# Gated attention of a six-stage decoder kernel: from a loop over groups to a written-out pipeline, with row-tiled products

## The chip, the cores and the metric

The kernel runs on one core of a Trainium2 chip. The metric is the device time of one execution in microseconds (us), given as the median of several runs. "Faster" and "slower" mean less and more of it.

## What is computed

The program is a two-layer decoder on `x` of 4 batches by 512 positions by 256 features. Six stages run one after the other, each reading and rewriting `x` in SBUF: gated attention, context attention, experts, self-attention, cross-attention, quantized feed-forward. Only the first is changed. Its reference, cut to what matters (16 query heads, 4 key heads, head size 64; x is layer-normed first, and the result is added to x):

```python
qkv = silu(conv4(concat([x @ Wq, x @ Wk, x @ Wv])))      # causal, 4 taps per channel
g = -exp(A_log) * softplus(x @ Wa + dt_bias)             # log decay per head and position
alpha, beta = sigmoid(x @ Walpha), sigmoid(x @ Wb)
v = v * beta; k = k / (norm(k) + 1e-6); q = q / 8
def step(Hkk, Hkv, q, k, v, g):
    Hkk = exp(g) * Hkk + outer(k, k); Hkv = exp(g) * Hkv + outer(k, v)
    xq = q
    for _ in range(2): xq = q - 0.25 * xq @ Hkk
    return xq @ Hkv
o = o * alpha; o = o * rsqrt(mean(o * o) + 1e-6) * norm_w
return o.reshape(B, T, 1024) @ Wo
```

## The kernel before, in words

The stage works on 16 groups, one for each of 4 batches and 4 key heads; a group holds the 4 query heads of one key head and 512 positions, cut into 4 chunks of 128. Inside a chunk the recurrence is written as masked products with a decay matrix `Dm`; between chunks it goes through states `Hb`.

For each group TensorE runs `attend(n)`, then the projection of the next group (`project`, L356), then `out(n)`. In `attend`:

- transposes of k and v (L364, L366); decays: the gates `g` are summed up along the positions by fp32 matmuls with a triangle of ones, once into `Ed` (start decays, L373), once for each head into `Dm` (L383 and L387, on a bf16 mask that is multiplied with the identity), and once into the bias `negG` (L377);
- transposes of the normed keys (L393) and the states (L399);
- three rounds r = 0, 1, 2. Each has a weights product W (L411: keys `kTn` against queries `X`, in halves cc = 0, 1 of two chunks each), a multiplication with `Dm` on VectorE (L598), and a second product: Y (L424 from inside the chunk, L428 from the state) in rounds 0 and 1, O (L435, L440) in round 2. From Y VectorE makes the next `X1` (L601) and its decayed copy `Xs` (L607).

Two heads q = 0, 1 share the 128 partitions of `X`. In W each is multiplied with its own copy of the keys, of which the other half is zero, so that every matmul is 128 rows deep.

After the rounds VectorE gates O (L614), sums the squares (L621), scales (L625), copies the transposes of L450 (L632), and adds the product with `Wo` (L457) to x (L640). Between these it runs the convolution of the next group (L507, L510: 16 passes of 512 columns). ScalarE does silu, exp, norms and some copies; GpSimd does nothing in this stage.

The order is that of the program: every engine has its instructions in one queue, in nested hardware loops (`Fori`) with running semaphore counts. TensorE's queue holds a group's work strictly in sequence, except that L356 of group n + 1 stands ahead of `out(n)`. There are no due times or costs. All 8 PSUM banks are assigned by hand: 0 to 3 for projection and W, 4 and 5 for transposes and Y, 6 and 7 for decays, states, O and the output. SyncE loads `w`, `taps` and `wo` anew for every group.

```python
mm = pe.matmul(pair(cc)[:, q, c % 2], kTn[:, q, c, :], X[:, c],          # L411
               start=True, stop=True)
pe.matmul(pair(cc)[:, q, c, i, :], bc(g[:, 2 * cc + c, 2 * i + q:2 * i + q + 1], [P, P]),
          k.tri[:], start=False, stop=c == 1 and i == 1)                 # L387
```

Of the kernel before, what the change touches and what calls it, by code (L numbers as in the profile page):

```python
# [24 lines left out]
P = 128  # L25
# [13 lines left out]
CW = G4 * HK + 3 * HK  # L39
# [211 lines left out]
def gated_attention(nc, k, d):  # L251
    ctx = ExitStack()
    with ctx:
        sb, ps, sem = tools(nc, ctx, "ga")
        xn, xT = sb("xn", [P, NT, D]), sb("xT", [P, KD, NT * P])
        w = sb("w", [P, KD, CW])
        wsm = sb("wsm", [P, KD, SMALL])
        taps = sb("taps", [P, 4, KW])
        rows = sb("rows", [P, 2 * HQ])
        wo = sb("wo", [P, 2, D])  # L260
        wos = sb("wos", [P, 2, D])
        normw = sb("normw", [P, 1])
# [36 lines left out]
        s_w, s_t, s_wo, s_nw = (sem(x) for x in ("w", "taps", "wo", "normw"))
        s_proj, s_small, s_conv, s_smallc, s_az, s_es, s_l1 = (  # L300
            sem(x) for x in ("proj", "small", "conv", "smallc", "az", "es", "l1"))
        s_g, s_G, s_Gc, s_E, s_Ee, s_D, s_De = (sem(x) for x in ("g", "G", "Gc", "E", "Ee", "D", "De"))
        s_silu, s_kvt, s_ssk, s_nk, s_kn, s_v, s_kT, s_kTc = (
            sem(x) for x in ("silu", "kvt", "ssk", "nk", "kn", "v", "kT", "kTc"))
        s_KVw, s_st, s_H, s_W, s_Wm, s_Y, s_X, s_Xs = (
            sem(x) for x in ("KVw", "st", "H", "W", "Wm", "Y", "X", "Xs"))
        s_O, s_o, s_sq, s_ss, s_ro, s_on, s_oT, s_oTc, s_out, s_x = (
            sem(x) for x in ("O", "o", "sq", "ss", "ro", "on", "oT", "oTc", "out", "x"))
# [9 lines left out]
        def pair(cc):

            return bank[:, 2 * cc:2 * cc + 2, :].rearrange("p q (c i t) -> p q c i t", c=2, i=2)  # L320

        def Y(cc):
            return bank[:, 4 + cc, :].rearrange("p (c i t) -> p c i t", c=2, i=2)

        O = bank[:, 6:8, :].rearrange("p a (c i q f) -> p (a c) i q f", c=2, i=2, q=2)

        with nc.Block() as block:
            @block.sync
            def _(sp):
                sp.dma_start(normw[:], d["ga_normw"]).then_inc(s_nw, 16)  # L330
                sp.dma_start(rows[:], d["ga_rows"]).then_inc(s_nw, 16)
                sp.dma_start(wsm[:], d["ga_small"].rearrange("(h p) n -> p h n", p=P)).then_inc(s_nw, 16)
                with sp.Fori(0, B) as b:
                    with sp.Fori(0, HKV) as j:
                        n = b * HKV + j
# [9 lines left out]
            def _(pe):  # L345
                pe.sem_inc(s_proj, PRIMED)
                pe.wait_ge(s_nw, 48)

                def project(n, b):


# [2700 lines left out]
```

## Time and profile before

| | |
|---|---|
| Median of 3 runs | 3333.77 us (3330.25 to 3335.84) |
| The profiled execution, its own time | 3334.34 us |
| Its span, first to last instruction | 3332.6 us |
| Mean granted TensorE clock | 0.919 of full speed |
| Gated attention: first load to last addition to x | 14.0 to 924.0 us of the span |

In a profile PE is TensorE's matmuls, PEld its weight loads, DVE VectorE, ACT ScalarE, POOL GpSimd, SP the queue that issues transfers. L411 is line 411 of the kernel. An fp32 matmul shows as two records. Where a view merges instructions, "x16" counts records and the second figure is the stretch from the first's start to the last's end. "idle before" is the time in which the engine stood still ahead of these instructions, with what ended it.

### The profile page before, as it was taken

The numbers are of one execution on the slowest core, as the hardware profiler recorded it, in microseconds if no ns is written. First come the engines' busy times: TensorE is split into PE (matmuls) and PEld (weight loads), VectorE is DVE, ScalarE is ACT, GpSimd is POOL, SyncE is SP. The second block draws the span as 40 slices with busy tenths as digits, with TensorE's granted clock in tenths as the row PEclk, the third lists the DMA queues.
The fourth block names the chain that finished last, engine by engine and source line by source line (L and its number), as shares of the span: only waits on it lengthen the run. The fifth ranks groups of instructions, "written<-read, shape, count | busy, mean of one in ns | idle before, by whom it ended". The sixth has DMA issues, their size and how long they took to land. (4 is left out here: it accounts for less than half of the span.)

```text
span 3332.6 us, 41212 instructions
## 1 busy us (share of the span) xinstructions
PE 2773.2 (83%) x14956; PEld 1616.4 (49%) x14956; DVE 1924.4 (58%) x3722; ACT 1241.0 (37%) x2050; POOL 423.5 (13%) x234
## 2 busy tenths in 40 slices
PE   5888888898879669993577787689999999999968
PEld 4666666666646558882233332233333343343336
DVE  5666666667634411114466554667767767777485
ACT  2232323323223112221143344156656656656620
POOL 0000000000011221111333111532023005000000
PEclk8999999999979689996688888799999999999989
DMA  1000000000020555552121121522224113212000
GB/s 44 15 12 14 12 14 12 18 9 18 0 87 1 128 187 183 187 164 80 48 67 27 48 66 43 148 65 78 42 41 116 37 40 94 72 30 49 1 27 26
DMA packets 158517, 195.71 MB, mean 59 GB/s; under 512 B 21341, under 2 KB 138729, under 8 KB 158377
## 3 DMA queue, kind: packets, MB, share of 16 engines
q1 hardware_dynamic: 154632, 183.57, 20.6%
q0 software_dynamic: 3744, 10.26, 0.8%
q8 instruction: 89, 1.46, 0.2%
q14 instruction: 52, 0.42, 0.0%
HBM read 140.36 MB, written 53.43 MB: 58 GB/s over the span
## 5 line engine op out<-in xcount | busy, mean ns | idle before, releaser
L2807 DVE TENSOR_REDUCE xa_part<-xa_bank 128x1 f32<-128x400 f32 (+5 forms) x1280 | 630.3, 551 | 206.5 <-PE xa_bank L2644 150.6
L2893 ACT ACTIVATE xa_pr<-xa_bank 128x1024 f32<-128x1024 f32 (+4 forms) x544 | 494.8, 947 | 316.6 <-PE xa_bank L2705 206.2
L2644 PE MATMUL xa_bank<-xa_con_k,xa_con_q 96*128 96x400 bf16 (+1 forms) x1024 | 299.3, 342 | 14.6 <-DMA xa_con_k<-con_k_parts 2.3
L2705 PE MATMUL xa_bank<-xa_con_q,xa_con_k 99*128 99x512 bf16 (+1 forms) x832 | 245.9, 381 | 7.3 <-ACT xa_pr L2893 7.0
L2644 PEld LDWEIGHTS xa_bank<-xa_con_k,xa_con_q 96*128 96x128 bf16 x1024 | 88.9, 97 | 307.5 <-DVE xa_part L2807 193.3
L2728 PE MATMUL xa_bank<-xa_pr,xa_con_V 128*32 128x512 f32 (+1 forms) x1664 | 224.7, 609 | 0.6 <-ACT xa_pr L2893 0.6
L1471 ACT ACTIVATE ex_hT<-ex_bank,ex_b 128x256 f32<-128x256 f32 x184 | 77.3, 471 | 306.0 <-PE ex_bank L1313 306.0
L1810 DVE TENSOR_REDUCE sa_at_part<-sa_bank 128x1 f32<-128x512 f32 x256 | 158.8, 682 | 48.7 <-PE sa_bank L1665 48.6
L1903 ACT ACTIVATE sa_at_pr<-sa_bank 128x1024 f32<-128x1024 f32 x128 | 125.4, 1024 | 136.2 <-PE sa_bank L1696 135.8
L411 PE MATMUL ga_bank<-ga_X,ga_kTn 128*128 128x256 f32 x768 | 175.3, 381 | 0.0
L1313 PE MATMUL ex_bank<-ex_xgT,ex_W 128*128 128x256 f32 x736 | 165.2, 383 | 0.9 <-DVE ex_xgT L1411 0.9
L1327 PE MATMUL ex_bank<-ex_W,ex_hT 128*128 128x256 f32 x736 | 162.7, 379 | 0.0
L411 PEld LDWEIGHTS ga_bank<-ga_X,ga_kTn 128*128 128x128 f32 x768 | 142.2, 190 | 23.5 <-issue 5.8
L1313 PEld LDWEIGHTS ex_bank<-ex_xgT,ex_W 128*128 128x128 f32 x736 | 141.6, 193 | 20.9 <-issue 1.2
L733 ACT ACTIVATE ga_sq<-ga_o 128x1024 f32<-128x1024 f32 x16 | 16.9, 1057 | 349.5 <-DVE ga_o L614 349.5
L1327 PEld LDWEIGHTS ex_bank<-ex_W,ex_hT 128*128 128x128 f32 x736 | 138.1, 190 | 17.9
L1665 PE MATMUL sa_bank<-sa_sa_k,sa_sa_q 96*128 96x512 bf16 x256 | 105.1, 453 | 40.8 <-DMA sa_sa_k<-sa_k_parts 23.2
L598 DVE TENSOR_TENSOR ga_Wm<-ga_bank,ga_Dm 128x1024 f32<-128x1024 f32 x96 | 117.6, 1225 | 35.9 <-PE ga_bank L411 34.1
L843 POOL TENSOR_TENSOR ca_prod<-ca_xn,ca_ub 128x1024 f32<-128x1024 f32 x4 | 9.4, 2352 | 1010.1 <-DVE ca_qb L1024 922.0
L510 DVE SCALAR_TENSOR_TENSOR ga_cv<-ga_bank,ga_taps,ga_cv 128x511 f32<-128x511 f32 (+2 forms) x192 | 134.0, 738 | 1.8
L356 PE MATMUL ga_bank<-ga_xT,ga_w 128*128 (+3 forms) x256 | 120.7, 613 | 0.9 <-DVE ga_small L522 0.9
L2705 PEld LDWEIGHTS xa_bank<-xa_con_q,xa_con_k 99*128 99x128 bf16 (+1 forms) x832 | 77.8, 100 | 83.4 <-ACT xa_pr L2893 23.9
(413 smaller groups left out, 4680.7 us busy)
## 6 DMA issues: line engine op xcount, KB each, us to landing
ex_W<-in_ex_w SPq DMA_DIRECT2D x46, 1024.0 KB, 5.5
con_k_parts<-xa_parts SPq DMA_DIRECT2D x24, 400.2 KB
xa_con_k<-con_k_parts SPq DMA_DIRECT2D x16, 600.4 KB, 8.1
ga_w<-in_ga_w SPq DMA_DIRECT2D x16, 448.0 KB
xa_con_k<-con_k_parts SPq DMA_DIRECT2D x16, 400.2 KB, 9.7
sa_q_parts<-sa_parts SPq DMA_DIRECT2D x48, 128.0 KB
sa_sa_q<-sa_q_parts SPq DMA_DIRECT2D x16, 384.0 KB, 3.9
own_q_parts<-xa_parts SPq DMA_DIRECT2D x48, 128.0 KB
```

Of the source, the lines that this page charges most:

```text
L356: mm = pe.matmul(bank[0:M, m, :], w[:, h, m * P:m * P + M], xT[:, h, bass.ds(b * T, T)], start=h == 0, stop=h == KD - 1)
L411: mm = pe.matmul(pair(cc)[:, q, c % 2], kTn[:, q, c, :], X[:, c], start=True, stop=True)
L510: ins = dve.scalar_tensor_tensor(cv[0:M, m, lag:], bank[0:M, m, 0:T - lag], taps[0:M, m, KW - 1 - lag:KW - lag], cv[0:M, m, lag:], ALU.mul ...
L1313: mm = pe.matmul(bank[:, f // 2, (f % 2) * GT:(f % 2 + 1) * GT], W1[u][:, h, f * P:(f + 1) * P], xgT[v][:, h, :], start=h == 0, stop=h == ...
L1327: mm = pe.matmul(bank[:, 4 + v, s * D:(s + 1) * D], hT[v][:, f, s * P:(s + 1) * P], W2[u][:, f, :], start=f == 0, stop=f == FT - 1)
L1810: dve.reduce_max(self.part[:, t, h, chunk:chunk + 1], self.bank[:, 4 + side % self.SIDES, 0:N], axis=AX).then_inc(self.side_free, 1)
L1903: act.activation(self.pr[0:kn, pair % self.PROBS, :, 0:hi - lo], self.bank[0:kn, r:r + 2, 0:hi - lo], ACT.Exp, scale=self.SCALE).then_inc( ...
L2644: mm = pe.matmul(dst[:, 0:N], kind.q[u][0:Heads.ROWS, h, t * P:(t + 1) * P], kind.k[u][0:Heads.ROWS, h, at:at + N], start=True, stop=True)
L2705: mm = pe.matmul(self.bank[0:kn, 2 * (pair % 2) + a, 0:hi - lo], kind.k[u][0:Heads.FULL, 2 * pp + a, at:at + kn], kind.q[u][0:Heads.FULL, ...
L2728: mm = pe.matmul(self.bank[h * SH:(h + 1) * SH, 7, lo:hi], kind.V[0:kn, kt, 4 * g + h, :], self.pr[0:kn, (pair + h // 2) % 4, h % 2, 0:hi ...
L2807: dve.reduce_max(self.part[:, t, h, chunk:chunk + 1], src[:, 0:N], axis=AX).then_inc(free, 1)
L2893: act.activation(self.pr[0:kn, pair % 4, :, 0:hi - lo], self.bank[0:kn, r:r + 2, 0:hi - lo], ACT.Exp, scale=self.SCALE).then_inc(self.weig ...
```

## The change

The stage becomes a class `Gated`, whose engines run written-out queues without loops over 16 groups.

- A group's three rounds are twelve steps, `STEPS`: W(0,0), W(0,1), Y(0,0), Y(0,1), W(1,0), ... W(2,1), O(2,0), O(2,1). After each step TensorE does side jobs of neighbour groups: the projection P of group n + 2 (three jobs of 512 columns instead of four, since k and v now share one), the decays D (4), E (2), transposes kvT, kT and states st (2) of group n + 1, and the transposes oT (2) and products Wo (2) of group n - 1.
- All side jobs share two PSUM banks, 6 and 7, in turn: a job waits until the job two before it has been copied out. W keeps banks 0 to 3, Y and O use 4 and 5.
- W is row-tiled: keys and queries of each head are read from their own 64 partitions, without zero padding.
- The gates are summed up once, before the groups, for a batch's 16 heads (`Gf`). GpSimd splits the sums into three bf16 parts (`Grow`, 96 rows). D and E are then one bf16 matmul each that picks a head's row, D on top of the mask.
- Of the convolution two of three jobs go to ScalarE (copy out of PSUM) and GpSimd (4 products, 3 additions, 512 columns each); the third stays on VectorE (4 passes). GpSimd also takes `KVw` (before L577), the first `Xs` (L582, L583), the scaling `on` (L625) and `wo` times `norm_w` (L569, now once). The copy of oT goes to ScalarE. `KKV`, `Dm`, `Ed`, `X0`, `Xs`, `kTn`, `Hb` get two buffers.
- `w`, `taps` and `wo` of all heads are loaded once.

```diff
-CW = G4 * HK + 3 * HK
+CW = G4 * HK + 2 * HK
+class Gated:
+    RING = 2
+    def plan(self):
+        self.start = self.enter(self.of("P", 0, 3) + self.of("D", 0, 4) + self.of("E", 0, 2) + self.of("kvT", 0, 1)
+                                + self.of("kT", 0, 1) + self.of("P", 1, 3) + self.of("st", 0, 2))
+        for n in range(self.GROUPS):
+            at = [[] for _ in self.STEPS]
+            if n + 2 < self.GROUPS:
+                for s, job in zip((0, 1, 2), self.of("P", n + 2, 3)):
+            if n + 1 < self.GROUPS:
+                for s, job in zip((3, 4, 5, 6), self.of("D", n + 1, 4)):
+                at[4] += self.of("kvT", n + 1, 1)
+                at[6] += self.of("kT", n + 1, 1)
+                for s, job in zip((7, 8), self.of("E", n + 1, 2)):
+                for s, job in zip((9, 10), self.of("st", n + 1, 2)):
+            if n:
+                for s, job in zip((7, 8, 9, 10), self.of("oT", n - 1, 2) + self.of("Wo", n - 1, 2)):
...
+        if job.turn:
+            pe.wait_ge(self.ring_free[job.bank], job.turn)
...
+        elif what == "D":
+            head = j * G4 + x
+            pe.matmul(dst, self.k.identb[:], bc(self.k.mask_kq[:].unsqueeze(1), [P, TT, P]), start=True, stop=False)
+            mm = pe.matmul(dst, bc(self.sel[:, head:head + 1], [96, P]), self.Grow[:, b, :], start=False, stop=True)
...
+            for c in range(2 * cc, 2 * cc + 2):
+                for q in range(2):
+                    half = slice(q * HK, (q + 1) * HK)
+                    mm = pe.matmul(self.pair(cc)[:, q, c % 2], self.kTn[u][half, c, :], X[half, c],
+                                   start=True, stop=True)
...
+    def vector(self, dve):
+        for n in range(self.GROUPS):
+            self.dve_weigh(dve, n, 0, 0)
+            self.dve_weigh(dve, n, 0, 1)
+            if n:
+                self.dve_sum(dve, n - 1)
+            conv = range(KW) if n + 2 <= last else ()
+            for lag in conv[:1]:
+                self.dve_convolve(dve, n + 2, lag)
+            self.dve_next(dve, n, 0, 0)
+            for lag in conv[1:2]:
+                self.dve_convolve(dve, n + 2, lag)
+            self.dve_next(dve, n, 0, 1)
+            for lag in conv[2:3]:
+                self.dve_convolve(dve, n + 2, lag)
+            self.dve_weigh(dve, n, 1, 0)
+            for lag in conv[3:]:
+                self.dve_convolve(dve, n + 2, lag)
+            self.dve_weigh(dve, n, 1, 1)
+            if n < last:
+                self.dve_keys(dve, n + 1)
+            self.dve_next(dve, n, 1, 0)
+            self.dve_next(dve, n, 1, 1)
+            self.dve_weigh(dve, n, 2, 0)
+            self.dve_weigh(dve, n, 2, 1)
+            for x in range(2):
+                if n < last:
+                    self.dve_states(dve, n + 1, x)
+                if n:
+                    self.dve_add(dve, n - 1, x)
+            self.dve_output(dve, n, 0)
+            self.dve_output(dve, n, 1)
...
+    def scalar(self, act):
+        for n in range(self.GROUPS):
+            if n:
+                self.act_square(act, n - 1)
+            if n + 2 <= last:
+                for x in range(2):
+                    self.act_project(act, n + 2, x)
+            if n < last:
+                self.act_decay(act, n + 1, 0)
+            if n:
+                self.act_root(act, n - 1)
+            if n < last:
+                self.act_decay(act, n + 1, 1)
+                self.act_norms(act, n + 1)
+                self.act_decay(act, n + 1, 2)
+                self.act_decay(act, n + 1, 3)
+                self.act_keys(act, n + 1)
+            for x in range(2):
+                if n < last:
+                    self.act_start_decay(act, n + 1, x)
+                if n:
+                    self.act_output(act, n - 1, x)
+            if n + 2 <= last:
+                self.act_silu(act, n + 2)
+            if n < last:
+                self.act_states(act, n + 1)
...
+    def gpsimd(self, pool):
+        for x in range(2):
+            self.pool_convolve(pool, 0, x)
+        self.pool_rows(pool, 0)
+        self.pool_weigh(pool, 0)
+        self.pool_first(pool, 0)
+        for x in range(2):
+            self.pool_convolve(pool, 1, x)
...
+        for n in range(self.GROUPS):
+            if n:
+                self.pool_norm(pool, n - 1)
+            if n + 2 <= last:
+                self.pool_convolve(pool, n + 2, 0)
+            if n < last:
+                self.pool_weigh(pool, n + 1)
+            if n + 2 <= last:
+                self.pool_convolve(pool, n + 2, 1)
+            if n < last:
+                self.pool_first(pool, n + 1)
+            if n < B - 1:
+                self.pool_rows(pool, n + 1)
```

## Rows read from the trace of the kernel before

**Rows 1.** The page: span, and busy time of each engine.
```profile
span 3332.6 us, 41212 instructions
PE 2773.2 (83%) x14956; PEld 1616.4 (49%) x14956; DVE 1924.4 (58%) x3722; ACT 1241.0 (37%) x2050; POOL 423.5 (13%) x234
```
**Rows 2.** One line, L640: min/median/max ns, first and last start (us).
```profile
L640 DVE TENSOR_TENSOR c_x<-ga_bank,c_x x16: 1216/1225/1226, 117.5 to 922.8; 128x1024 f32 x12, 128x1024 f32<-128x1024 f32 x4
```
**Rows 3.** Busy time by stretch; then granted clock, DMA share, GB/s.
```profile
117.50:922.80 805.30, 699.31 (x3973) 510.25 (x3971) 534.93 (x827) 250.78 (x657) 0.00 (x0) 0.97 0.04 12
60.00:70.00 10.00, 7.35 (x37) 6.55 (x38) 7.49 (x12) 4.53 (x13) 0.00 (x0) 0.66 0.05 18
```
**Rows 4.** Timeline of one group, TensorE's rows: start, duration (us).
```profile
333.84 2.02 PE L373 MATMUL ga_bank<-c_tri,ga_gd 128*128 128x128 f32 x16 [0.70 <-DVE c_x L640]
...
337.47 0.38 PE L383 MATMUL ga_bank<-c_mask_kq,c_identb 128*128 128x512 bf16 x1
337.69 1.05 PE L387 MATMUL ga_bank<-c_tri,ga_g 128*128 128x128 f32 x8
...
347.23 3.72 PE L411 MATMUL ga_bank<-ga_X,ga_kTn 128*128 128x256 f32 x16
...
350.88 1.08 PE L424 MATMUL ga_bank<-ga_Wm,ga_KKV 128*64 128x256 f32 x8
...
351.89 0.71 PE L428 MATMUL ga_bank<-ga_Xs,ga_Hb 128*128 128x128 f32 x4
352.53 0.65 PE L424 MATMUL ga_bank<-ga_Wm,ga_KKV 128*64 128x256 f32 x4
...
365.90 1.00 PE L440 MATMUL ga_bank<-ga_KKV,ga_Wm 128*128 128x64 f32 x8
...
370.76 7.43 PE L356 MATMUL ga_bank<-ga_xT,ga_w 128*128 x16
...
378.02 1.04 PE L450 MATMUL ga_bank<-c_ident,ga_on 128*128 128x128 f32 x8
...
381.08 3.72 PE L457 MATMUL ga_bank<-ga_wos,ga_oT 128*128 128x256 f32 x16 [2.02 <-DVE ga_oT L632]
```
**Rows 5.** Groups of VectorE by line, 120 to 924 us.
```profile
L510 DVE SCALAR_TENSOR_TENSOR ga_cv<-ga_bank,ga_taps,ga_cv 128x511 f32<-128x511 f32 (+2 forms) x171 | 119.4, 738 | 1.5
L598 DVE TENSOR_TENSOR ga_Wm<-ga_bank,ga_Dm 128x1024 f32<-128x1024 f32 x90 | 110.2, 1225 | 33.6 <-PE ga_bank L411 31.9
L601 DVE SCALAR_TENSOR_TENSOR ga_X<-ga_bank,ga_X 128x512 f32<-128x512 f32 x60 | 41.5, 692 | 51.9 <-PE ga_bank L428 51.9
L607 DVE TENSOR_TENSOR ga_Xs<-ga_X,ga_Ed 128x256 f32<-128x256 f32 (+1 forms) x60 | 33.5, 559 | 2.0
```
**Rows 6.** Groups of ScalarE by line, 120 to 924 us.
```profile
L715 ACT ACTIVATE ga_Dm<-ga_bank,ga_negG 128x128 f32<-128x128 f32 x240 | 65.3, 383 | 9.2 <-DVE ga_negG L566 6.3 <-PE ga_bank L387 2.9
```
**Rows 7.** Groups of GpSimd by line, whole span.
```profile
L2095 POOL TENSOR_TENSOR sa_full<-sa_full,sa_parts 128x1024 f32<-128x1024 f32 x8 | 17.0, 2130 | 0.6
...
L2093 POOL TENSOR_TENSOR sa_parts<-sa_full,c_one 128x1024 bf16<-128x1024 f32 x8 | 15.1, 1892 | 63.2 <-DVE sa_full L2048 63.2
...
L843 POOL TENSOR_TENSOR ca_prod<-ca_xn,ca_ub 128x1024 f32<-128x1024 f32 x4 | 9.4, 2352 | 1010.1 <-DVE ca_qb L1024 922.0 <-DVE ca_xn L975 88.0
```
**Rows 8.** Timeline of the self-attention stage, VectorE and GpSimd.
```profile
1936.93 1.89 POOL L2093 TENSOR_TENSOR sa_parts<-sa_full,c_one 128x1024 bf16<-128x1024 f32 x1
1937.05 1.81 DVE L1823 TENSOR_TENSOR sa_at_rest<-sa_at_mx,sa_at_m 128x16 f32<-128x16 f32 x1
```
**Rows 9.** One line, L1823: min/median/max ns, first and last start (us).
```profile
L1823 DVE TENSOR_TENSOR sa_at_rest<-sa_at_mx,sa_at_m x16: 174/176/1811, 1641.9 to 2027.2; 128x16 f32<-128x16 f32 x16
```
**Rows 10.** Timeline of the start of the stage.
```profile
47.20 0.76 DVE L522 COPY ga_small<-ga_bank 128x576 f32<-128x576 f32 x1 [11.72 <-PE ga_bank L466]
...
55.97 1.40 DVE L507 TENSOR_SCALAR ga_cv<-ga_bank,ga_taps 128x512 f32<-128x512 f32 x2
...
62.38 1.12 PE L364 MATMUL ga_bank<-c_ident,ga_kT 128*128 128x128 f32 x4 [5.10 <-ACT ga_vT L692]
```

More of the change, by code:

```diff
@@ L302, in gated_attention @@
[L302 to L308, printed above, removed]
@@ L318, in pair @@
[L318 to L325, printed above, removed]
+        ga = Gated(nc, k, sb, ps, sem)
         with nc.Block() as block:
@@ L344, in _ @@
+            @block.gpsimd
+            def _(pool):
+                ga.gpsimd(pool)
             @block.tensor
             def _(pe):
-                pe.sem_inc(s_proj, PRIMED)
-                pe.wait_ge(s_nw, 48)
-                def project(n, b):
-                    pe.wait_ge(s_w, n * 16 + 16)
-                    for m in (2, 3, 0, 1):
-                        M = P if m < 3 else HK
-                        for h in range(KD):
-                            mm = pe.matmul(bank[0:M, m, :], w[:, h, m * P:m * P + M], xT[:, h, bass.ds(b * T, T)],
-                                           start=h == 0, stop=h == KD - 1)
-                        mm.then_inc(s_proj, 1)
@@ L461, in _ @@
-                for b in range(B):
-                    ln.turn(pe, b)
-                pe.wait_ge(ln.s_xT, B)
-                for t in range(NT):
-                    for h in range(KD):
-                        mm = pe.matmul(bank[:, t // 8, (t % 8) * SMALL:(t % 8 + 1) * SMALL],
-                                       xT[:, h, t * P:(t + 1) * P], wsm[:, h, :], start=h == 0, stop=h == KD - 1)
-                mm.then_inc(s_small, 1)
-                pe.wait_ge(s_smallc, 1)
-                project(0, 0)
@@ L472, in batch @@
-                def batch(b, last):
-                    with pe.Fori(0, HKV - 1) as j:
-                        n = b * HKV + j
-                        attend(n)
-                        project(n + 1, b)
-                        out(n)
-                    attend(b * HKV + (HKV - 1))
-                    if not last:
-                        project(b * HKV + HKV, b + 1)
-                    out(b * HKV + (HKV - 1))
-                with pe.Fori(0, B - 1) as b:
-                    batch(b, False)
@@ L647, in _ @@
-                ln.stats(dve)
-                ln.scale(dve)
-                for b in range(B):
-                    ln.keep(dve, b)
-                gates_of_all()
-                group_gates(0)
-                for half in range(2):
-                    for lag in range(KW):
-                        convolve(0, lag, half)
-                def batch(b, last):
-                    with dve.Fori(0, HKV - 1) as j:
-                        n = b * HKV + j
-                        attend(n)
-                        out(n, b, True)
-                    attend(b * HKV + (HKV - 1))
-                    out(b * HKV + (HKV - 1), b, not last)
@@ L752, in _ @@
-                with act.Fori(0, B - 1) as b:
-                    batch(b, False)
-                batch(B - 1, True)
+                ga.scalar(act)
 def context_attention(nc, k, d):
```

943 lines of the change are left out of this document (557 added, 386 removed).

## The prediction

> **What bounds it now.** I read the page first: TensorE is busy 83% of the span, more than any other engine [rows 1]. The stage comes next. Its 16 additions to x start from 117.5 to 922.8 us, so a group takes 805.3 / 15 = 53.7 us [rows 2]. In that stretch TensorE is busy 699 of 805 us, VectorE 535, ScalarE 251, GpSimd 0 [rows 3]: per group 46.6, 35.7, 16.7 and 0. TensorE does nearly all its work in sequence and stands idle 7 us per group at handovers, as the 2.02 us ahead of L457 [rows 4]. No engine hides the others fully, and 14 to 62.4 us is a prologue [rows 10]. Outside the stage the edit touches nothing, so the whole effect lies before 924.0 us, where L640 ends [rows 2]. My sum is made against the profiled execution's own 3334.3 us, 0.6 above the median of 3333.8. About 0.2% (7 us) is what a measurement of this kernel can tell from no change.
>
> **TensorE's work per group.** Durations are starts to next starts in rows 4, at full clock.
> - W: 16 records in 3.72 us per round, 0.2325 each, six halves of 1.86. The change runs two heads of 64 rows. The trace shows no row-tiled pair. The nearest row is the column-tiled pair of L424: 8 records pass from 350.88 to 351.89, 1.01 us, where 8 of L411 take 1.86 [rows 4]. Two tiles at once are thus seen in fp32, with columns. Bounds for a half: 0.93 (two at once) to 1.86 (one after the other), and above that if the heads also wait for each other's drain. I take 0.93, by the nearest row, plus 0.12: four L428 records behind L424 take 0.64, where L387 passes four in 0.52 [rows 4], so a change of tiling costs 0.12. W is 6 x 1.05 = 6.3, where it was 11.1.
> - Y: 1.65 for the first half (350.88 to 352.53 [rows 4]), 2.4 for the second (one chunk more with a state); two rounds 8.2. O: 365.90 to 370.76, 4.9. Both unchanged.
> - P: 12 records where there were 16 in 7.43: 5.6.
> - D: now L383 and eight L387, 0.22 + 1.05 = 1.27 less overlap, four times, 4.4. After it the mask and one bf16 matmul of 512 columns. L383 is the nearest row: 0.22 to the next start, 0.38 alone. So D costs 0.45 (bound 0.76), four times 1.8. E: 2.02 becomes 2 x 0.25 = 0.5.
> - kvT, kT 0.6 each (half of L450's 8 records), st 1.8, oT 1.1, Wo 3.7, as now.
>
> Sum: 6.3 + 8.2 + 4.9 + 5.6 + 1.8 + 0.5 + 1.2 + 1.8 + 4.8 = 35.1 us.
>
> The page TensorEngine Tiling (Array Packing) of the Trainium skill, section Tiling Modes, says that a change of tiling mode drains TensorE. The trace agrees (0.12 above). By that rule, counted at both ends of each W, a group would take 0.7 us more and the total 11 us more.
>
> **The other engines per group.** VectorE [rows 5]: six L598 at 1.22, four L601 at 0.69, four L607 (0.56), one convolution job of four passes at 0.74 instead of 16, one sum 1.2, and eight or nine more passes of 128 to 512 columns (keys 1.5, states 1.8, output and addition 2.8): 22.6. ScalarE: 16 L715 of 0.27 apiece when back to back (65.3 / 240) [rows 6], states 2.6, silu and two table loads 4.5, norms, squares, and seven copies: 19. GpSimd: additions of 512 columns at half of L2095, 1.07; products with a broadcast operand at half of L2093, 0.95 [rows 7]. 8 products and 6 additions are 14.0; `KVw` 3.4, `Xs` 1.6 and `on` 2.2 by L843's 2.3 ns per column [rows 7]. 21.2 in all, up to 24.5 if every operation goes at L843's rate. So TensorE stays the fullest engine, and the question is which waits are left.
>
> **The walk through a group.** T = 0 is the start of W(0,0); handovers at 0.15 us are my estimate. W(0,0) to 1.05, P0 2.9, W(0,1) 3.95, P1 5.8, Y(0,0) 7.45, P2 9.3, Y(0,1) 11.75, D0 12.2, W(1,0) 13.25. The next job is D1. Its bank is P2's, and that is free only after the fourth convolution pass on VectorE. VectorE's queue from P2's end: pass 1 to 10.15, X1 and Xs to 11.3, pass 2 to 12.05, X1 and Xs to 13.4, pass 3 to 14.1, L598's successor for W(1,0) to 15.3, pass 4 to 16.0. **First new stall: D1 starts at 16.15, 2.9 us late**, and behind it stand kvT and W(1,1). kvT ends 17.2, W(1,1) 18.25, D2 18.7, Y(1,0) 20.35. D3 needs kvT's bank: ScalarE's norms reach 19.4, VectorE's multiplication for W(1,1) 19.65, its key passes 21.15. **Second stall: D3 starts at 21.3, 0.95 late.** kT 22.35, Y(1,1) 24.7, E0 and oT0 25.5, W(2,0) 26.55, E1 and oT1 27.3, W(2,1) 28.35, st0 29.55, Wo0 31.4, O(2,0) 33.7, st1 34.3, Wo1 36.2, O(2,1) 38.85. I find no third wait in that tail: each bank is copied out 1 us or more before it is wanted. Pace: 35.1 + 2.9 + 0.95 = 38.95 us.
>
> GpSimd beside it: the scaling can start at 14.1 (ScalarE forms the root after D0's exp), 16.3, convolution 23.3, `KVw` 26.7 (first chunks 25.6, wanted at 28.35), second convolution 33.7, `Xs` 35.3. Then silu and a table load on ScalarE to 36.3 and the first state copy 37.2, wanted by the next Y(0,0) at 44.65. The slack of this chain is 7.4 us. Where it runs out, it paces the stage.
>
> **Start and end.** The gates were done at 55.97 [rows 10]; two larger memsets add 1.4. Now they must also pass a matmul, a copy, and GpSimd's split, which stands behind two convolutions of 7.0 (raw at 52.5: to 66.5) and takes 6.1: 72.6. The four exps of D follow (78.0), Ed, silu with two table loads (83.7), norms, keys and kT (87.3), P of group 1, st: W(0,0) near 97 to 99. Then ScalarE sits in silu(1) until GpSimd's convolution of group 1 ends (106) plus 3, so P0's bank is late and P2 starts at 109.4: as if the group had started at 102. Group 0 lacks oT and Wo (4.8): 34.1. Thirteen groups at 38.95 are 506.4. Group 14 has no P and no first stall: 30.4. Group 15 has only rounds, oT and Wo: 26. Output, root, scaling, transposes, Wo and the last addition: 12. Sum 102 + 34.1 + 506.4 + 30.4 + 26 + 12 = 710.9. The clock was 0.97 of full speed over the groups [rows 3]; 35.1 us of work at 0.97 is 1.1 more, fifteen times 16. The stage ends at 727 instead of 924, 197 less. Loads are fewer and hidden, as now; fetching written-out code is costed at nothing because the later stages are written out too and TensorE is 83% busy [rows 1]. **3334 - 197 = 3137 us.**
>
> **Rivals.**
> 1. *The W halves don't overlap: the tiling doesn't do what it says.* A half stays at 1.86. For: no row shows row tiles. Against: L424's pairs. The walk then gives D1 17.9 (stall 2.2) and a pace of 43.1: fifteen times 4.2 is 63 us, 3200. With extra drains 3220. Chance 0.20.
> 2. *GpSimd paces it.* For: VectorE's 16-column L1823 takes 0.176 as a rule but 1.81 where GpSimd runs L2093 from 1936.93 to 1938.82 [rows 8, 9]: it ends as that one ends. Such an operation, with two operands in SBUF, is L607's successor, four per group. Two of the four fall at 11 and 13 us, where GpSimd is idle in my walk, so I cost them at nothing; if GpSimd is late they meet, up to 1 us each, on the chain that frees D1's bank. GpSimd 24.5 instead of 21.2 and four blockings of 0.7 make 6.1 of the 7.4 us slack; 5 us beyond the slack makes the pace 44: 3137 + 75 = 3212. Chance 0.17. The SBUF — State Buffer page of the Trainium skill, section SBUF: two separate sides, says the same: VectorE and GpSimd share a port pair by an exclusive lock, and the loser waits for the whole instruction. The trace agrees with its 1.81 us.
> 3. *Better than the walk.* Column pairs pass at 0.2153 per step, start-up overlaps more, the clock stays full: 37 us per group, 3137 - 16 - 30 = about 3090. Chance 0.10.
> 4. *Slower than before: the clock.* TensorE stood idle 5.1 us before L364 and the granted clock over 60 to 70 us was 0.66 [rows 3, 10]. The new stalls come every group, in short pieces between guarded jobs. If the clock fell for long, the work of 35.1 would grow; the stage loses its gain at a pace of 40 + 197 / 15 = 53, a mean clock of 35.1 / 49 = 0.71. At 0.66 it is 57 per group, 3390. Against: 7 us idle of 54 left it at 0.97, the new share is 4 of 39. Chance 0.03.
>
> The forecast keeps 0.50. The range runs from the better case to rival 2 with some room, 3085 to 3225. Every case but the fourth is faster by over 0.2%; a gain that just vanishes I give 0.01: faster 0.96, same 0.01, slower 0.03.
>
> **What would show it.** Starts of the x additions 39 to 40 us apart. W records in pairs, 8 in about 0.95; if in 1.86, rival 1. D1 idle near 3 us with VectorE's last convolution pass as releaser; if Y or st waits for GpSimd or for the copies of states, rival 2. TensorE's busy time near 35 per group, GpSimd's 21. L607's successor 0.43 and 0.69; longer means blocking. The first W near 98 us. The prediction is wrong if the pace is over 45 or the first W comes after 115.

## The result, and the profile after

The changed kernel takes 3137.36 us (median of 4 runs, 3132.39 to 3144.61), where the kernel before took 3332.9 in the runs beside it: a ratio of 0.9415, 95% interval 0.9394 to 0.9435. The forecast was 3137. The total hits, but two of its parts were wrong by 7 to 9 us each, with opposite signs. Of two kernels below, e9 and e10, one run in four was slow (over 5000 us, for a reason that no trace here shows), and their medians are over the other three.

The page of the changed kernel, span and busy time of each engine (before: [rows 1]):

```profile
span 3136.4 us, 39042 instructions
PE 2609.3 (83%) x14158; PEld 1442.1 (46%) x14158; DVE 1720.0 (55%) x3351; ACT 1261.8 (40%) x2103; POOL 830.8 (26%) x622
```

TensorE lost 164 us of work, VectorE 204, and GpSimd took over 407. TensorE's share of the span is 83% in both kernels: an average over six stages says nothing of what happened in this one.

Two single lines: the sum of squares, once per group (from the third on it starts 5.3 us into the next group), and the additions to x, now 32 halves (before: [rows 2]).

```profile
L2876 DVE TENSOR_REDUCE ga_sso<-ga_xn x16: 1206/1209/1220, 152.2 to 715.8; 128x16 f32<-128x1024 f32 x16
L2892 DVE TENSOR_TENSOR c_x<-ga_bank,c_x x32: 690/692/693, 178.2 to 728.8; 128x512 f32<-128x512 f32 x32
```

The stage ends at 728.8 + 0.7 = 729.5 instead of 924.0, 194.5 earlier, and the whole kernel is 195.5 faster: the effect lies in this stage alone, as forecast. Single starts of L2876 give the **pace**. Between its third (230.69) and its thirteenth (623.85) lie ten groups of 39.3 us, where 53.7 stood before.

Busy time by stretch (columns as in [rows 3]: TensorE, weight loads, VectorE, ScalarE, GpSimd; then clock, DMA share, GB/s): the pipeline's middle, and the start up to the first W.

```profile
222.00:621.40 399.40, 365.49 (x2180) 232.01 (x2178) 229.34 (x324) 185.07 (x480) 240.58 (x228) 0.97 0.00 1
...
14.00:102.90 88.90, 48.15 (x184) 32.41 (x184) 48.46 (x112) 19.97 (x51) 39.37 (x42) 0.73 0.10 31
```

At 39.3 us a group, TensorE is busy 365.49 / 399.4 of it, 36.0 us, and idle 3.3. VectorE has 22.6, ScalarE 18.2 and GpSimd 23.7 us of work per group. So TensorE still bounds the stage, at 92% instead of 87%.

The timeline of one group, TensorE, VectorE and GpSimd (start, duration; before: [rows 4]):

```profile
397.95 0.74 DVE L2819 SCALAR_TENSOR_TENSOR ga_cv<-ga_bank,ga_taps,ga_cv 128x509 f32<-128x509 f32 x1
...
398.84 0.38 PE L2654 MATMUL ga_bank<-c_mask_kq,c_identb 128*128 128x512 bf16 x1 [2.55 <-DVE ga_cv L2819]
...
399.80 2.06 PE L2698 MATMUL ga_bank<-ga_X,ga_kTn 64*128 64x256 f32 x8
...
403.05 1.21 DVE L2828 TENSOR_SCALAR ga_nke<-ga_nk 128x4 f32<-128x4 f32 x1
...
405.68 0.38 PE L2654 MATMUL ga_bank<-c_mask_kq,c_identb 128*128 128x512 bf16 x1 [0.96 <-DVE ga_KKV L2835]
...
422.88 1.13 PE L2698 MATMUL ga_bank<-ga_X,ga_kTn 64*128 64x256 f32 x8
423.94 1.98 PE L2650 MATMUL ga_bank<-ga_xT,ga_w 128*128 128x512 f32 x4
```

Both forecast stalls are there, with the forecast releasers. L2654 is the mask with which a decay job begins. D1 waits 2.55 us for the fourth convolution pass (L2819), D3 0.96 for the keys (L2835). A W half (L2698) passes in 1.06 us, 422.88 to 423.94, for 1.05 forecast. But the W half right behind the first stall takes 2.06 us: TensorE's clock has dropped. The windows of 2 us show it:

```profile
400.00:402.00 2.00, 2.00 (x9) 1.12 (x10) 0.09 (x1) 1.94 (x13) 2.00 (x3) 0.50 0.00 0
```

A granted clock of 0.50 is 1.2 GHz of 2.4. In some groups it falls and in others not. Two groups in a row, each from its W(0,0) to the next:

```profile
422.88:461.48 38.60, 34.85 (x216) 22.29 (x215) 22.57 (x32) 17.27 (x47) 23.20 (x22) 1.00 0.01 1
461.48:501.42 39.94, 36.42 (x216) 22.90 (x215) 23.32 (x32) 18.61 (x49) 23.18 (x22) 0.96 0.00 1
```

The fall makes 1.6 us more work of the same instructions, and 1.3 of it reaches the pace. Of the thirteen groups from 145.07 to 658.55 us three keep the full clock (38.6 us), eight lose it (39.9 to 40.3), and two lose it but have no second stall (38.8): in these two VectorE's small L2828 on the way to the keys took 0.45 and 0.16 us, where in the six others from 264 to 540 us it took 0.53 to 1.21.

### The profile page after: what moved, and what is told of

Its sections match the earlier page's. It is cut to its first block and busy times, and to the rows that moved or that the text cites. A ratio compares the mean times of both kernels' runs of the same rounds, so it can differ in the third digit from the quotient of the medians.

```text
span 3136.4 us, 39042 instructions
## 1 busy us (share of the span) xinstructions
PE 2609.3 (83%) x14158; PEld 1442.1 (46%) x14158; DVE 1720.0 (55%) x3351; ACT 1261.8 (40%) x2103; POOL 830.8 (26%) x622
## 5 line engine op out<-in xcount | busy, mean ns | idle before, releaser
L2165 PE MATMUL xa_bank<-xa_con_k,xa_con_q 96*128 96x400 bf16 (+1 forms) x1024 | 300.5, 344 | 13.4 <-DMA xa_con_k<-con_k_parts 2.9
L2458 POOL TENSOR_TENSOR xa_parts<-xa_full,c_one 128x1601 bf16<-128x1601 f32 (+1 forms) x15 | 42.1, 2806 | 569.8 <-ACT xa_full L2393 450.0
L2981 ACT ACTIVATE ga_Dm<-ga_bank,ga_negG 128x128 f32<-128x128 f32 x256 | 72.9, 369 | 163.9 <-PE ga_bank L2655 163.8
L1186 PE MATMUL sa_bank<-sa_sa_k,sa_sa_q 96*128 96x512 bf16 x256 | 104.6, 451 | 40.3 <-DMA sa_sa_k<-sa_k_parts 22.4
L3146 POOL TENSOR_TENSOR ga_cv<-ga_cv,ga_lagged 128x511 f32<-128x511 f32 (+2 forms) x96 | 122.3, 1274 | 7.5
L782 POOL DMA_INDIRECT ex_parts<-ex_yo,ex_xg x46 | 44.2, 961 | 297.1 <-DVE ex_yo L944 290.1
L2698 PE MATMUL ga_bank<-ga_X,ga_kTn 64*128 64x256 f32 x768 | 118.1, 431 | 0.0
L2165 PE MATMUL xa_bank<-xa_own_k,xa_own_q 96*128 96x128 bf16 (+3 forms) x256 | 73.2, 320 | 39.0 <-DMA xa_own_k<-own_k_parts 20.0
```

The costliest lines, as they stand in the source:

```text
L2165: mm = pe.matmul(dst[:, 0:N], kind.q[u][0:Heads.ROWS, h, t * P:(t + 1) * P], kind.k[u][0:Heads.ROWS, h, at:at + N], start=True, stop=True)
L2698: mm = pe.matmul(self.pair(cc)[:, q, c % 2], self.kTn[u][half, c, :], X[half, c], start=True, stop=True)
L3146: pool.tensor_tensor(cv[:, x, lag:], cv[:, x, lag:], lagged[:, lag - 1, lag:], ALU.add)\
```

## The experiments

Twelve kernels, each a small edit of the changed kernel, except where the kernel before is named. All were timed against the kernel before.

### Row tiles taken out of the pipeline (e1_padded)

```diff
-                    half = slice(q * HK, (q + 1) * HK)
-                    mm = pe.matmul(self.pair(cc)[:, q, c % 2], self.kTn[u][half, c, :], X[half, c],
+                    mm = pe.matmul(self.pair(cc)[:, q, c % 2], self.kTn[u][:, q, c, :], X[:, c],
```

(The keys get their zero halves back, with two memsets and two copies.)

> The pipeline with the padded keys of before: every W matmul is 128 rows deep again. Forecast theory (the pace is TensorE's work plus two waits for a bank): a half of W goes from 1.06 to 1.86 us, the wait ahead of D1 shrinks from 2.55 to about 1.8, the pace goes from 39.3 to about 43.5, and the time to about 3200 us. Rival (GpSimd's chain and its shared port set the pace): TensorE has room, pace within 0.5 us of 39.3, time 3137 to 3145.

Measured: 3166.63 us, ratio 0.9498 (0.9478 to 0.9517); pace 41.0. The pipeline without row tiles already brings 166 of the 195 us. From its windows and its timeline:

```profile
180.00:620.00 440.00, 410.66 (x2292) 291.06 (x2290) 237.25 (x343) 197.47 (x514) 257.13 (x243) 1.00 0.00 1
```

```profile
411.61 0.38 PE L2657 MATMUL ga_bank<-c_mask_kq,c_identb 128*128 128x512 bf16 x1 [2.06 <-DVE ga_cv L2821]
```

A pace of 43.5 and 3200 us were expected: less than half of that step came. A half costs 1.74 us instead of 1.06, so the tiles do overlap, and rival 1 falls. But row tiles win only 41.0 - 39.3 = 1.7 us per group. TensorE is busy 410.66 / 440 x 41.0 = 38.3 us, against 34.8 in the changed kernel at full clock (e3, below): 3.5 us more work (six halves of 0.68, less 0.09 that each change into row tiles adds to the job before it). Here, though, the stall ahead of D1 is 2.06 instead of 2.55, and with it the clock stays at 1.00 (180 to 620 us). The faster W makes TensorE arrive earlier at a bank that VectorE frees no earlier: 0.6 us of the 3.5 goes into longer waits and 1.2 into a lower clock.

### Row tiles alone, in the kernel before (e2_rows_in_loop)

```diff
-    mm = pe.matmul(pair(cc)[:, q, c % 2], kTn[:, q, c, :], X[:, c],
+    half = slice(q * HK, (q + 1) * HK)
+    mm = pe.matmul(pair(cc)[:, q, c % 2], kTn[half, c, :], X[half, c],
```

> The loop kernel of before with row-tiled W alone, nothing else changed. Theory that the row tiles carry the gain: 4.8 us per group, 16 groups, 77 us: 3256 us. My theory: Y(0) of rounds 1 and 2 then starts when VectorE's multiplication of the first half ends, 2.6 instead of 3.65 us after W, and in round 0 the state copies on ScalarE end at about the old time, so only 2.4 us per group come through: about 3295 us, and VectorE shows as releaser of the Y matmuls.

Measured: 3292.14 us, ratio 0.9878 (0.9859 to 0.9897), 40 us faster. Its timeline of TensorE, and its groups of TensorE from 120 to 880 us:

```profile
339.49 2.00 PE L412 MATMUL ga_bank<-ga_X,ga_kTn 64*128 64x256 f32 x16
342.20 1.08 PE L425 MATMUL ga_bank<-ga_Wm,ga_KKV 128*64 128x256 f32 x8 [0.72 <-DVE ga_Wm L599]
```

```profile
L425 PE MATMUL ga_bank<-ga_Wm,ga_KKV 128*64 128x256 f32 x480 | 71.7, 397 | 30.8 <-DVE ga_Wm L599 30.8
L441 PE MATMUL ga_bank<-ga_KKV,ga_Wm 128*128 128x64 f32 x480 | 66.7, 267 | 10.7 <-DVE ga_Wm L599 10.7
```

A W of 16 records takes 2.00 us, where it took 3.72 [rows 4]: three times 1.72 is 5.2 per group. The padded second half had hidden the multiplication of the first. That is now the wait ahead of Y and O, 41.5 us in 760, or 2.8 per group, where the kernel before has none. The rest, 2.4 us, times 16 is 38 of the 40. In either kernel about half of what row tiles save goes to waits for VectorE and, in the pipeline, to the clock that falls behind them.

### The first stall, taken away in two ways (e3_pass_first, e4_p2_early)

e3 runs the fourth convolution pass ahead of the multiplication for W(1,0):

```diff
-            for lag in conv[2:3]:
+            for lag in conv[2:]:
                 self.dve_convolve(dve, n + 2, lag)
             self.dve_weigh(dve, n, 1, 0)
-            for lag in conv[3:]:
-                self.dve_convolve(dve, n + 2, lag)
```

e4 puts P2 right behind P1 (`zip((0, 1, 1), ...)` for `(0, 1, 2)`) and its passes ahead of the two `dve_next` of round 0, two and two.

> VectorE's fourth convolution pass ahead of its multiplication for W(1,0). Forecast theory: the wait ahead of D1 goes from 2.55 to 1.3 us; if the clock no longer falls behind it, the 0.65 us per group that this costs is gone too. Time 3120 (wait alone) to 3112 us (with the clock). Rival (GpSimd's chain): no change, 3134 to 3140.

> Job P2 right behind P1, ahead of Y(0,0), and VectorE's passes 1 and 2 ahead of X(0,0), 3 and 4 ahead of X(0,1). Forecast theory: no wait ahead of D1 is left, the clock stays full, the wait ahead of D3 stays near 1 us, pace about 36.1, time about 3095 us. Rival (GpSimd's chain): the wait reappears ahead of Y(0,0) or st with ScalarE's state copies or GpSimd's KVw as releaser, pace 38 or more, time 3120 or more.

Measured: e3 3115.44 us (0.9343, 0.9323 to 0.9364), pace 37.6; e4 3110.7 (0.9336, 0.9317 to 0.9355), pace 37.07. The windows of e3, then its timeline, then e4's:

```profile
180.00:620.00 440.00, 406.70 (x2492) 259.05 (x2490) 265.47 (x374) 209.71 (x558) 280.14 (x264) 1.00 0.00 1
```

```profile
311.47 0.38 PE L2654 MATMUL ga_bank<-c_mask_kq,c_identb 128*128 128x512 bf16 x1 [1.54 <-DVE ga_cv L2819]
...
316.98 0.38 PE L2654 MATMUL ga_bank<-c_mask_kq,c_identb 128*128 128x512 bf16 x1 [1.22 <-DVE ga_KKV L2835]
```

```profile
396.27 1.08 PE L2669 MATMUL ga_bank<-ga_KVw,ga_KKV 128*64 128x256 f32 x8 [1.39 <-POOL ga_KVw L3153]
```

In e3 the stall is 1.0 us shorter and the second one 0.3 longer, but the pace gains 1.7: the clock is back at 1.00. In e4 the stall is gone, and a new wait stands ahead of the states, for GpSimd's `KVw`: TensorE is now early enough to see that GpSimd begins its scaling late. That is why e4 missed its 3095.

### The root ahead of the first decay (e9_root_first)

e4, with ScalarE's root moved. In e4 GpSimd's scaling waits for the root, and that stands behind D0's exp:

```diff
-            if n < last:
-                self.act_decay(act, n + 1, 0)
             if n:
                 self.act_root(act, n - 1)
             if n < last:
+                self.act_decay(act, n + 1, 0)
                 self.act_decay(act, n + 1, 1)
```

> The order of e4_p2_early, and ScalarE's root of the previous group ahead of the first exp of D. In e4 the pace is 37.07 us with two waits left: 0.82 ahead of D3 and 1.39 ahead of st0, the latter on GpSimd's KVw. GpSimd begins a group with the scaling, which waits for the root; with the root earlier its chain begins about 5 us sooner. Theory: the wait ahead of st0 is gone, pace 35.7, time 3110 - 14 x 1.39 = 3091 us. Rival (GpSimd's amount of work counts, not where it begins): the wait stays over 1 us, time over 3104.

Measured: 3097.37 us (0.9294, 0.9273 to 0.9314), pace 36.33. The groups of TensorE, 180 to 620 us:

```profile
L2716 PE MATMUL ga_bank<-ga_Wm,ga_KKV 128*64 128x256 f32 x384 | 57.3, 398 | 5.6 <-DVE ga_Wm L2861 5.6
...
L2654 PE MATMUL ga_bank<-c_mask_kq,c_identb 128*128 128x512 bf16 x48 | 18.4, 384 | 12.1 <-DVE ga_KKV L2835 12.1
```

GpSimd is no longer named. What is left, 17.7 us in twelve groups, is 1.5 per group, all on VectorE. The median lies between the forecast and the rival's bound: e4's wait of 1.39 was gone, but D3's rose from 0.82 to 1.0 and a Y came to wait 0.46.

### GpSimd made slower (e5_idle2, e5_idle10)

Two or ten products of 512 columns per group whose result nobody reads, ahead of the second convolution: 1.27 us each.

> Two idle operations of 512 columns more per group on GpSimd (1.27 us each), between KVw and the second convolution. Forecast theory: GpSimd's chain has 5.9 us of slack (state copies done at 422.9 us, wanted by Y(0,0) at 428.8), so nothing changes: 3130 to 3145. Rival (GpSimd sets the pace): 2.5 us more per group, 3172.

> Ten such operations, 12.7 us per group. Both theories expect a slower kernel; the forecast theory by what goes beyond the slack, 12.7 - 5.9 = 6.8 us in 14 groups, 3232; the rival by all of it, 178 us, 3315. Where VectorE's four Xs meet more GpSimd work, up to 1 us more per group.

Measured: 3145.73 (0.9454, 0.9438 to 0.9469) and 3292.74 (0.9891, 0.9874 to 0.9907). With two, the pace stays (39.27), though the sum of the first group comes 7.0 us later. At most 2.6 of these are owed to the idle operations: group 1 already began 4.4 late, at 149.47 instead of 145.07 us, and the first idle operation ran only at 142.39, ahead of no wait of TensorE in group 0. With ten the pace is 49.9, and the group of TensorE with the wait reads (200 to 620 us):

```profile
L2719 PE MATMUL ga_bank<-ga_Wm,ga_KKV 128*64 128x256 f32 x270 | 50.8, 486 | 69.5 <-ACT ga_Hb L3027 69.5
```

Nine waits of 7.4 to 8.1 us, 7.7 on average, for the copies of states. One of them:

```profile
360.68 1.15 ACT L2972 ACTIVATE ga_X<-ga_cv 128x512 f32<-128x512 f32 x2 [18.71 <-POOL ga_cv L3149]
...
363.14 2.57 ACT L3027 ACTIVATE ga_Hb<-ga_Hs 64x256 f32<-64x256 f32 x6
364.08 1.97 PE L2719 MATMUL ga_bank<-ga_Wm,ga_KKV 128*64 128x256 f32 x8 [7.53 <-ACT ga_Hb L3027]
```

Y(0,0) starts 0.94 us after the first copy does: it needs only the first of three pairs. The ten operations took 13.4 us (387.88 to 401.27) and 7.7 came through, so the slack of GpSimd's chain was **5.7 us**, not 7.4. The changed kernel's own timeline agrees:

```profile
422.05 2.57 ACT L3024 ACTIVATE ga_Hb<-ga_Hs 64x256 f32<-64x256 f32 x6
...
428.84 1.08 PE L2716 MATMUL ga_bank<-ga_Wm,ga_KKV 128*64 128x256 f32 x8
```

The first pair is done at about 422.9, and the Y that needs it starts at 428.8, 5.9 later. ScalarE is named as the releaser and GpSimd is the cause: ScalarE's silu waits for GpSimd's convolution, and the copies stand behind it. The 3232 on record was missed by 61 us. The waits are 0.9 longer than expected, and the clock falls behind them (0.88 over 180 to 620 us; the Y above takes 1.97 us for 1.08), which makes TensorE's work 38.7 us per group for 36.0.

### Epsilon on ScalarE (e6_eps_act)

```diff
-        dve.tensor_scalar(self.nke[:], self.nk[:], EPS, None, ALU.add).then_inc(self.s_rk, 1)
+        act.activation(self.nke[:], self.nk[:], ACT.Identity, bias=self.k.eps[:]).then_inc(self.s_rk, 1)
```

> The changed kernel with the addition of eps to the key norms on ScalarE instead of VectorE. That VectorE operation of 4 columns takes 0.79 us on average where 0.17 is its time alone; theory: it waits for GpSimd's port. Without it the keys are done 0.8 less 0.2 earlier, the wait ahead of D3 goes from 0.9 to about 0.3, pace down 0.6, time 3128 us. Rival (the wait ahead of D3 comes from ScalarE's norms): no change, 3134 to 3140.

Measured: 3127.66 us (0.9391, 0.937 to 0.9413), pace 38.8. The operation on four columns is gone from VectorE, and the waits for `KKV` ahead of D3 fell from 9.4 to 3.5 us (180 to 620 us of both). The pace fell by 0.5, for 0.6 expected, which speaks against the rival, ScalarE's norms. In the changed kernel the groups of VectorE and GpSimd (180 to 620 us) are:

```profile
L2828 DVE TENSOR_SCALAR ga_nke<-ga_nk 128x4 f32<-128x4 f32 x11 | 8.7, 790 | 0.0
...
L2871 DVE TENSOR_TENSOR ga_Xs<-ga_X,ga_Ed 128x256 f32<-128x256 f32 (+1 forms) x44 | 32.3, 734 | 1.5
```

```profile
L3146 POOL TENSOR_TENSOR ga_cv<-ga_cv,ga_lagged 128x510 f32<-128x510 f32 (+2 forms) x68 | 86.5, 1271 | 5.3
```

Four columns take 0.79 us on average and 1.21 in the timeline above, from 403.05 to 404.26; GpSimd's L3146 began at 402.97, so at 1.27 apiece its first addition ended at 404.24. VectorE waits until it ends.

### The start shortened (e7_start)

The gates product is one operation instead of 16, its 12 copies move to ScalarE (7 there), and GpSimd's split goes ahead of its second convolution.

> Start of the stage: VectorE's 16 gate products become one, the copies that follow go to ScalarE, and GpSimd splits the sums ahead of its second convolution. Theory of the shared port: VectorE's 28 small operations took 12.8 us between 53.7 and 66.6 only because each waited for a running GpSimd operation; without them the first W starts near 93 instead of 102.9 and the time is about 3128. Rival (other work bounds the start, GpSimd's convolutions above all): the first W moves by 3 us or less, time 3134 or more.

Measured: 3133.43 us (0.941, 0.9394 to 0.9426), and 3128 was expected. The first W starts at 96.0 instead of 102.9 (93 was expected), and the last sum at 709.0 instead of 715.8. In the change and the six kernels above that start with the same queues the first W stands at 102.9 to 105.9, so the gain is real, though the median of 4 us less is within the spread. The start of the changed kernel, all four engines:

```profile
53.73 7.10 DVE L2786 SCALAR_TENSOR_TENSOR ga_gall<-ga_sp,ga_ea 128x16 f32<-128x16 f32 x16
...
56.70 3.93 POOL L3146 TENSOR_TENSOR ga_cv<-ga_cv,ga_lagged 128x511 f32<-128x511 f32 x3
...
60.86 5.71 DVE L2794 COPY ga_g<-ga_gall 128x64 f32<-128x64 f32 x12
...
65.03 4.02 POOL L3146 TENSOR_TENSOR ga_cv<-ga_cv,ga_lagged 128x511 f32<-128x511 f32 x3
66.63 6.42 PE L2748 MATMUL ga_bank<-c_tri,ga_g 128*96 128x128 f32 x32 [11.54 <-DVE ga_g L2794]
67.85 1.23 DVE L2801 COPY ga_beta<-ga_gates 128x16 f32<-128x16 f32 x1
68.69 0.59 ACT L3059 ACTIVATE ga_Gf<-ga_bank 96x512 f32<-96x512 f32 x1 [14.68 <-PE ga_bank L2748]
69.10 0.16 DVE L2801 COPY ga_beta<-ga_gates 128x16 f32<-128x16 f32 x1
69.36 1.04 POOL L3113 TENSOR_TENSOR ga_Grow<-ga_Gf,c_one 96x512 bf16<-96x512 f32 x1 [0.31 <-ACT ga_Gf L3059]
...
75.15 1.15 POOL L3123 TENSOR_TENSOR ga_Grow<-ga_Gf,ga_Grow 32x512 bf16<-32x512 f32 x1
```

28 operations of 16 and 64 columns take 12.8 us, because GpSimd convolves beside them: a copy of 16 columns takes 1.23 us beside it and 0.16 in the gap at 69.1. TensorE, idle for 11.5 us, then runs the gates at a clock near one half (0.57 over 66.6 to 73.1 us).

But these late gates are hardly what the start waits for. GpSimd's split stands behind its two convolutions, which end at 69.05, and it waits 0.31 us for the sums. With the split left there, faster gates could have gained no more than that. What gains in e7 is the split ahead of the second convolution (62.6 to 69.5 instead of 69.4 to 76.3), and that pays only because the sums are there in time. The run changed both at once, so this division rests on the trace.

### Decays from fp32 rows (e8_fp32_rows, e11_fp32_no_wait)

D and E read the fp32 sums (32 rows, two records) instead of three bf16 parts (96 rows, one record); GpSimd's splitting is gone.

```diff
-            mm = pe.matmul(dst, bc(self.sel[:, head:head + 1], [96, P]), self.Grow[:, b, :], start=False, stop=True)
+            mm = pe.matmul(dst, bc(self.sel[0:32, head:head + 1], [32, P]), self.Gf[0:32, b, :], start=False, stop=True)
```

> The decay jobs D and E from the fp32 sums instead of the three bf16 parts; GpSimd's splitting is gone. A job's second matmul takes 0.93 instead of 0.22 us. Six jobs make 4.3 us more work per group; 1.4 of it falls into the two waits for a bank (D0 ahead of D1's, D2 ahead of D3's), the clock may stay full (0.65 less), the start is 6 us shorter: 14 x 2.6 - 6 = 30 more, about 3167 us. Rival (the bf16 rows bring nothing, since waits set the pace): 3131 to 3140.

Measured: 3236.11 us (0.9725, 0.9709 to 0.9741), 70 above the expectation, pace 45.7. Its timeline of TensorE, and its windows:

```profile
409.46 0.38 PE L2654 MATMUL ga_bank<-c_mask_kq,c_identb 128*128 128x512 bf16 x1 [2.07 <-DVE ga_cv L2819]
...
411.46 2.08 PE L2698 MATMUL ga_bank<-ga_X,ga_kTn 64*128 64x256 f32 x8
...
419.49 2.07 PE L2655 MATMUL ga_bank<-ga_Gf,ga_sel 32*128 32x512 f32 x2
```

```profile
200.00:620.00 420.00, 401.35 (x2029) 230.13 (x2029) 203.22 (x294) 168.81 (x433) 210.38 (x200) 0.91 0.00 1
```

After the stall of 2.07 us TensorE works without a gap from 409.5 on, yet up to about 424 its records are twice as long as usual. I took it that the clock, and not the work, was the excess. e11 has the same fp32 rows in e4's order, which has no stall ahead of D1.

> The fp32 decays of e8_fp32_rows in the order of e4_p2_early, so that no wait stands ahead of D1. In e8 the granted clock was 0.91 and TensorE stayed at half speed for 13 us behind that wait while it never stood still. Theory A (the wait lets the clock fall, the work behind it only fails to bring it back): clock 1.00, pace 41 to 42, time about 3165. Theory B (the 32-row matmuls lower it by themselves): clock 0.95 or less, pace over 43, time over 3185.

Measured: 3154.37 us (0.9472, 0.9455 to 0.949), pace 40.27, and

```profile
180.00:620.00 440.00, 439.98 (x2406) 258.80 (x2404) 256.56 (x351) 197.82 (x515) 251.90 (x238) 1.00 0.00 1
```

TensorE is busy 439.98 of 440 us at clock 1.00. So fp32 rows cost 40.27 - 37.07 = 3.2 us per group (44 us in all against e4) where nothing waits, and the order with the stall of 2.07 us, with what the clock takes behind it, costs 82 on top (the same change of order is worth 27 with bf16 rows). The part "decays from bf16 rows" is a real gain of the change, 99 us in its own order (3236 to 3137), part of it through the clock. Row tiles are worth 29 there (e1). The two do not add up to the 195, and what the rest owes to overlap and what to the work moved to GpSimd and ScalarE, no run separates.

### Together (e10_all)

e9, e6 and e7 in one kernel.

> All found so far together: P2 early, passes early, root first, eps on ScalarE, the shorter start. Theory: waits ahead of D1 and st0 gone, D3's near 0.3, clock full: pace 35.3; with the start 5 us shorter 3091 - 5 - 7 = about 3079 us. Rival (a new wait, on GpSimd's state chain or on ScalarE, takes their place): pace 37, 3100.

Measured: **3079.92 us**, ratio 0.9253 (0.9233 to 0.9273), the fastest version, 57 us below the change. The time is the expected one; the pace is 0.7 above the expected 35.3. Its pace is 35.96:

```profile
180.00:620.00 440.00, 425.63 (x2630) 272.99 (x2628) 288.28 (x384) 223.84 (x600) 293.89 (x272) 1.00 0.00 1
```

What is left to gain by order alone is 1.2 us per group; the rest is TensorE's own work.

## Why the prediction was right, and where it was not

The paces of seven kernels are split into three terms: TensorE's work at full clock, its idle time (nearly all of it waits named in the trace), and what the clock takes. The first two columns are forecast and measured for the change. Work is the busy share times the pace and the idle time the rest, so each column adds up by construction. What it shows is that the work stays at 34.8 or 34.9 wherever only the order changes; the change's own groups at full clock give 34.85.

| us per group | forecast | change | e1 | e3 | e4 | e9 | e10 | e11 |
|---|---|---|---|---|---|---|---|---|
| TensorE's work at full clock | 35.1 | 34.8 | 38.3 | 34.8 | 34.8 | 34.9 | 34.8 | 40.3 |
| waits | 3.85 | 3.3 | 2.7 | 2.8 | 2.3 | 1.5 | 1.2 | 0.0 |
| clock | 1.1 | 1.2 | 0 | 0 | 0 | 0 | 0 | 0 |
| pace | 40.05 | 39.3 | 41.0 | 37.6 | 37.1 | 36.3 | 36.0 | 40.3 |

1. **TensorE's work**: right in sum, 34.8 for 35.1, and 1.06 measured for the 1.05 of a row-tiled half. But the two terms of the half were mis-sized against each other. Within a half the pairs of records of the trace start 0.216 us apart, as single padded records do, so four pairs are 0.86 and not 0.93. The first step is 0.32, 0.10 more, the step to the next job 0.31, again 0.10 more, and the step from a 128-row job into the half 0.20, where into a padded half (e1) it is 0.11. A stretch of W thus pays about 0.3 for its two changes of tiling, not 0.12. The Trainium skill's page TensorEngine Tiling (Array Packing), section Tiling Modes, says that a change of mode drains TensorE; the trace agrees, with 0.2 on the way in and 0.10 on the way out.
2. **The two stalls**: right in place and in releaser, 2.55 for 2.9 and 0.96 for 0.95 (0 in two groups, 1.2 at full clock). No third wait stood in the tail, as the walk had it.
3. **The clock**: the right size (1.2 for 1.1) for a wrong reason. The prediction carried over the 0.97 of before as if it were a property of the stage. In the change it falls behind the first stall: e1, e3, e4, e9 and e10 have shorter waits or none there, and all show 1.00. That the sizes agree is luck.
4. **GpSimd**: the step "additions of 512 columns at half of L2095, 1.07" was mis-sized. They take 1.27, products 1.03, and its work is 23.7 per group for 21.2. The slack towards the next Y(0,0) was 5.7 to 5.9 for 7.4. It held, so rival 2 did not come true. The same late chain feeds st0 through `KVw`, and there e4 uncovered it at once.
5. **L607's successor** (L2871) was costed at nothing extra and does lengthen, from 0.56 to 0.73 on average; another operation, which the walk had not looked at, L2828, lengthens from 0.16 (its shortest) to 0.79 on average. The Trainium skill's page SBUF — State Buffer, section SBUF: two separate sides, says that the loser of the lock waits for the whole instruction of the winner. The trace agrees: 1.21 us for four columns beside additions of 1.27.
6. **The start**: wrong by 9 us. Two steps failed. One is "the gates were done at 55.97; two larger memsets add 1.4": it took VectorE's small operations at their old length, and they are done at 66.6. It cost only the 0.31 us that GpSimd waits. The other is "behind two convolutions of 7.0 (raw at 52.5: to 66.5) and takes 6.1: 72.6", the mis-sized operations of point 4: the convolutions ran without a gap from 52.30 to 69.05, 16.75 us for 14.0, and the split ended at 76.3. From there to the first W it took 26.6 us for 24.4 to 26.4, and W came at 102.9 for 97 to 99. In group 0 the next convolution on GpSimd ended at 112.3 for 106, so P2 started at 115.5 for 109.4, and the clock was 0.80 over 103 to 120 us. Group 1 started at 145.1 for 136.1. e7 took the first W back to 96.0, by letting the split pass one convolution.
7. **The end**: from the start of group 15 to the last addition it took 40.7 us (688.8 to 729.5) for 38. The rounds took 25.2 for 26, the rest 15.5 for 12: the last transposes and the last Wo run at half clock behind a wait of 5.69 for the scaling, 1.97 and 6.15 us where 1.04 and 3.72 were usual [rows 4].

Added up, with the clock's 1.1 in each of the first fifteen groups of the forecast: group 1 starts 7.9 late, thirteen groups at 39.5 instead of 40.05 give back 7.2, group 14 (30.2 for 31.5) gives 1.3, and the end takes 2.7. The stage ends 2.1 after the forecast 727.4. That the sum came out at 3137 is partly luck: the start's error and that of the pace cancel.

**Rivals.** Rival 1 is refuted by e1 and e2, and even its price was off: the padded pipeline takes 3167 and not 3200, since a padded half costs 1.74 and not 1.86, the stalls shrink and the clock stays full. Rival 4 is not refuted as a mechanism: it is e8, whose clock fell to 0.91 with one stall of 2.07 us per group, and which was still faster than before. The better case (3090) did not come by itself; e9 (order alone) comes within 7 us of it and e10 passes it. The price of the start is shown by e7 only in part: its median moved by less than its trace.

## What to carry to other kernels

Speeding up one operation of a walk moves the wait behind it: ask of every saved microsecond which buffer TensorE now reaches too early, and move that buffer's release before counting the gain. When engines take on work in a prologue, price VectorE's small operations by the longest GpSimd instruction beside them, not by their own length, and then ask whether they are on the chain at all: here 9 us of lateness cost 0.3, and a mis-sized chain on the other engine cost 3.4. A releaser named in a trace (here ScalarE's copies) may only pass on the lateness of another engine; a few idle operations on the suspect measure its slack in one run.

## What the runs showed of the hardware that was not expected

- TensorE's clock fell to half after a wait of 2.55 us in some groups and not in others of the same kernel. With 2.06 us and 128-row W (e1) it did not fall (1.00 over 180 to 620 us); with 2.07 us and 32-row fp32 decays (e8) it fell, and stayed low for 13 us of unbroken work. So the length of the wait alone does not decide. Which property of the work around it does was not isolated.
- Two fp32 row tiles of 64 rows run at once in full: a pair of records starts every 0.216 us, as one padded record of 128 rows does. A change of tiling costs about 0.2 us on the way in and 0.10 on the way out, so that a half gains a factor of 1.64 (1.74 / 1.06) and two halves in a row 1.86 (3.72 / 2.00).
- VectorE's wait for GpSimd hits one-input operations as well: the addition of an immediate to four fp32 columns, and the fp32 copies of 64 columns at the start.
